# Attention and expert kernel: the f16 high half of the attention rows moves from VectorE to ScalarE, residual rows get four buffers, and projection tiles wait for their own bank alone

### What does this kernel compute?

```python
x = x + xattn(ctx_1024, layernorm(x), ...)     # x: 4 x 1024 x 256, ctx: 4 x 154 x 256
x = x + ffn(layernorm(x), ...)

def xattn(x, latents, ...):                    # 16 heads of 64
    x, lat = layer_norm(x, ...), layer_norm(latents, ...)
    q = lat @ Wq
    k, v = split(concatenate([x, lat], axis=1) @ Wkv)
    attn = softmax((q @ k.T) * 64 ** -0.5)     # for each head: 1024 x 1178
    return (attn @ v) @ Wout                   # rows of 16 * 64, back to 256

def ffn(x, ...):                               # 8 experts, hidden 1024
    expert, weight = top1(softmax(x @ Wg + bg))
    return weight * (silu(x @ W1[expert] + b1[expert]) @ W2[expert] + b2[expert])
```

### Which lines change?

ScalarE makes the high half of `att_rows` (at step 2 of the next head, or at the start of `put_out` for a batch's last head), and GpSimd's low half and the placing move from step 3 to step 6. The residual rows have four buffers in place of two; the first four are loaded ahead of the last pair's placing. A chunk waits for the chunk that last used its bank, and the projection's last parts of tiles 0 to 3 wait for none.

```diff
+def last_in_bank():
+    seen, before = {}, {}
+    for chunk, n in NUMBER.items():
+        if chunk[0] == "out" and chunk[2] in IN_ACC:
+            continue
+        before[chunk] = seen.get(n % 2, -1)
+        seen[n % 2] = n
+    return before
+
+BANK_BEFORE = last_in_bank()
...
-        x_both = sb("x_res", [P, 2 * D], F32)
-        x_res = [x_both[:, i * D:i * D + D] for i in range(2)]
+        x_four = sb("x_res", [P, 4 * D], F32)
+        x_both = x_four[:, 0:2 * D]
+        x_res = [x_four[:, i * D:i * D + D] for i in range(4)]
...
-        PLACE_STEP = 3
-        ATT_STEP = 3
+        HIGH_STEP = 2
+        LOW_STEP = 6
+        PLACE_STEP = 6
...
             def put_out(b):                                   # SyncE
+                def load(t):
+                    sp.dma_start(x_res[t], x_rows[b, :, t, :]).then_inc(res_loaded[t], 16)
+                if b + 1 < B:
+                    sp.wait_ge(zn_low, z_number(b + 1, 1, KD - 1) + 1)
+                for t in range(4):
+                    load(t)
                 place(PAIRS * (b + 1) - 1)
...
                 for t in range(NT):
-                    if t >= 2:
-                        sp.wait_ge(aux_done, NUMBER["out", b, t - 2] + 1)
-                    sp.dma_start(x_res[t % 2], x_rows[b, :, t, :]).then_inc(res_loaded[t % 2], 16)
+                    if t >= 1 and t + 3 < NT:
+                        sp.wait_ge(aux_done, NUMBER["out", b, t - 1] + 1)
+                        sp.dma_start(x_res[t - 1], x_rows[b, :, t + 3, :]).then_inc(res_loaded[t - 1], 16)
...
-                    if j == ATT_STEP and h > 0 and not closes(h - 1):      # GpSimd
+                    if j == LOW_STEP and h > 0 and not closes(h - 1):
...
+            def attended_high(h):                             # ScalarE
+                act.wait_ge(rows_taken, 2 * (h + 1))
+                at_least(act, att_placed, placed_before(h // 2))
+                nc.scalar.activation(att_of(0, h), att_rows[:, :, :], ACT.Copy).then_inc(att_high, 1)
+
             def head(h):
                 for j in range(JT):
+                    if j == HIGH_STEP and h > 0 and not closes(h - 1):
+                        attended_high(h - 1)
...
             def put_out(b):
+                attended_high(H * (b + 1) - 1)
...
-                dve.wait_ge(rows_taken, 2 * (h + 1))          # VectorE, take_rows
-                at_least(dve, att_placed, placed_before(h // 2))
-                nc.vector.tensor_copy(att_of(0, h), att_rows[:, :, :]).then_inc(att_high, 1)
...
             def produce(chunk):                               # TensorE
-                at_least(pe, aux_done, number - 1)
                 kind, g = chunk[0], chunk[1]
+                if kind != "out" or chunk[2] not in HELD:
+                    at_least(pe, aux_done, BANK_BEFORE[chunk] + 1)
```

More of the change, by code:

```diff
@@ L210 @@
 NUMBER = {chunk: n for n, chunk in enumerate(in_order())}
+HELD = range(4)
+IN_ACC = (2, 3)
+def last_in_bank():
[7 more added lines that the diff above has]
+BANK_BEFORE = last_in_bank()
 class Steps:
@@ L472, in attention @@
         att_placed = sem("att_placed")
-        res_loaded = [sem(f"res_loaded{i}") for i in range(2)]
+        res_loaded = [sem(f"res_loaded{i}") for i in range(4)]
         x2_stored = [sem(f"x2_stored{i}") for i in range(2)]
@@ L555, in attention @@
         EARLY, LATE = range(PAIRS - 1), range(PAIRS - 1, PAIRS)
-        HELD = range(4)
-        IN_ACC = (2, 3)
-        PLACE_STEP = 3
-        ATT_STEP = 3
+        HIGH_STEP = 2
+        LOW_STEP = 6
+        PLACE_STEP = 6
         def closes(h):
@@ L1133, in consume @@
                     dve.wait_ge(aux_full, number + 1)
-                    dve.wait_ge(res_loaded[t % 2], 16 * (g * (NT // 2) + t // 2 + 1))
+                    dve.wait_ge(res_loaded[t % 4], 16 * (g * (NT // 4) + t // 4 + 1))
                     at_least(dve, x2_stored[t % 2], 16 * g * (NT // 2))
-                    nc.vector.tensor_tensor(out=x2_keep[:, t, :], in0=bank[:, 0:D], in1=x_res[t % 2],
+                    nc.vector.tensor_tensor(out=x2_keep[:, t, :], in0=bank[:, 0:D], in1=x_res[t % 4],
                                             op=ALU.add).then_inc(aux_done, 1)
```

### Where does the old version spend its time?

How to read it: one execution, slowest core, us unless ns; L and a number is a source line. 1 busy time by engine, 2 the same in 40 slices (tenths; PEclk the granted TensorE clock), 3 DMA queues, 4 the chain that set the end, 5 groups by cost and what they waited for, 6 DMA issues and landing times. The chain is left out here.

```text
span 2123.1 us, 63009 instructions
## 1 busy us (share of the span) xinstructions
PE 1971.1 (93%) x25212; PEld 1324.5 (62%) x25212; DVE 1556.0 (73%) x2983; ACT 1496.8 (71%) x1970; POOL 1522.4 (72%) x878
## 2 busy tenths in 40 slices
PE   4999999999999999999999999999999998489997
PEld 1566666666666666676666666666666665357775
DVE  8777777876788888867888888677887873645554
ACT  3688877875887777858877778577777776056664
POOL 3699888984988888948888889578888887023332
PEclk8999999999999999999999999999999999799999
DMA  5332332233322222333322223223223231381110
GB/s 187 77 68 64 71 70 68 64 60 102 70 66 61 61 65 64 75 78 88 75 57 62 62 61 72 69 71 64 64 64 64 65 64 41 96 309 39 45 44 27
DMA packets 198208, 157.83 MB, mean 74 GB/s; under 512 B 113169, under 2 KB 163013, under 8 KB 196773
## 3 DMA queue, kind: packets, MB, share of 16 engines
q1 hardware_dynamic: 194181, 144.42, 28.0%
q0 software_dynamic: 3744, 9.39, 1.5%
HBM read 56.20 MB, written 26.15 MB: 39 GB/s over the span
## 5 line engine op out<-in xcount | busy, mean ns | idle before, releaser
L809 POOL TENSOR_TENSOR probs_split<-probs,probs_split 128x1024 f16<-128x1024 f32 x576 | 1229.8, 2148 | 233.7 <-ACT probs_split L919 222.9
L912 ACT ACTIVATE probs<-score 128x1024 f32<-128x1024 f32 (+1 forms) x640 | 655.4, 1024 | 356.4 <-PE score L1265 326.0
L1100 DVE TENSOR_REDUCE max_parts<-aux 128x1 f32<-128x512 f32 x1024 | 682.0, 687 | 75.4 <-PE aux L1265 67.4
L919 ACT ACTIVATE probs_split<-score 128x1024 f16<-128x1024 f32 (+1 forms) x640 | 653.9, 1022 | 0.0
L1384 PE MATMUL acc<-values,probs_split 128*128 128x65 f16 x5120 | 554.1, 193 | 10.1 <-POOL probs_split L809 9.8
L1388 PE MATMUL acc<-values,probs_split 128*128 128x64 f16 x4608 | 519.4, 194 | 0.0
L1389 PE MATMUL acc<-values,probs_split 128*128 128x65 f16 x4608 | 517.4, 192 | 0.0
L1384 PEld LDWEIGHTS acc<-values,probs_split 128*128 128x128 f16 x5120 | 461.5, 97 | 71.6 <-POOL probs_split L809 14.1
L1265 PE MATMUL aux<-k_high,q_both 128*128 128x512 f16 (+1 forms) x1536 | 458.2, 332 | 40.4 <-DVE max_parts L1100 29.4
L1265 PE MATMUL score<-q_both,k_high 128*128 128x512 f16 (+1 forms) x1280 | 483.8, 378 | 5.7 <-DMA q_max<-max_row 5.3
L1265 PE MATMUL score<-q_max,k_low 65*128 65x512 f16 (+1 forms) x1280 | 486.6, 380 | 0.0
(11 more groups left out here) (180 smaller groups left out, 2246.6 us busy)
## 6 DMA issues: line engine op xcount, KB each, us to landing
k_high<-raw SPq DMA_DIRECT2D x128, 147.2 KB, 2.5
q_both<-raw SPq DMA_DIRECT2D x128, 128.0 KB, 2.5
piece_in<-in_L_ffn_W SPq DMA_DIRECT2D x64, 256.0 KB, 3.1
halves<-piece_out SPq DMA_DIRECT2D x128, 128.0 KB, 2.4
k_low<-raw SPq DMA_DIRECT2D x64, 147.2 KB, 2.4
q_max<-raw SPq DMA_DIRECT2D x64, 128.0 KB, 2.5
w<-halves SPq DMA_DIRECT2D x16, 512.0 KB, 7.5
w<-halves SPq DMA_DIRECT2D x8, 1024.0 KB, 10.5
```

The costliest lines, as they stand in the source:

```text
L809: nc.gpsimd.tensor_tensor(out=low[0:r, :], in0=prob(h, j)[0:r, :], in1=high[0:r, :], op=ALU.subtract)\
L912: nc.scalar.activation(prob(h, j)[0:r, :], score[j % 2][0:r, :], ACT.Exp, scale=SCALE)\
L919: nc.scalar.activation(halves(h, j)[0][0:r, :], score[j % 2][0:r, :], ACT.Exp, scale=SCALE)\
L1100: nc.vector.tensor_reduce(max_parts[g % 2][:, t, c:c + 1], bank[:, :], AX.X, ALU.max)\
```

### How fast was the old version?

| | before |
|---|---|
| time, median of 3 runs | 2129.43 us (2125.11 to 2132.83) |
| the profiled execution | 2124.78 us, its span 2123.1 us, granted clock 0.98 |
| PE busy | 1971.1 us (93%) |
| DVE busy | 1556.0 us (73%) |
| ACT busy | 1496.8 us (71%) |
| POOL busy | 1522.4 us (72%) |

### Faster or slower?

Run time went down by 0.93%.

The changed kernel took 2106.52 us (median of four runs, 2105.08 to 2109.47), the kernel before 2127.27 us over its four runs (2123.42 to 2132.83). The ratio is 0.9907, 95% interval 0.9889 to 0.9925: about 20.7 us faster. The profiled execution took 2107.12 us, its span is 2105.4 us, 17.7 us under the span before.

A forecast was written before the change was run, and what follows sets the result against it. TensorE, busy 93% of the span, was taken to bound the kernel, so only its stalls give time. Batch ends 12 plus heads 6 minus GpSimd's step 1 made 17 us, from 2129 to 2112 us; range 2100 to 2124, 8 in 10.

The forecast's parts named there:

- 12 us at the batch ends: Output projection's batch ends: nearly all 9 us of residual-add waits, 2 to 3 us for the clock, 1 us at the last.
- 6 from the copy that leaves VectorE: Heads: VectorE loses a 0.43 us copy at 60 heads; 6 of TensorE's 11.5 us wait for the keys' low half goes.
- 1 for GpSimd's later step: Heads: GpSimd's subtraction moves to a later step, next to another one, priced as 1 us lost.
- TensorE's 9.1 us of waits for the residual adds: Three inner batch ends: early loads and the narrower bank wait remove nearly all 9 us of TensorE's waits.
- 2 to 3 us for the lower clock: Inner batch ends: gain added because matmuls after a stall run at a lower clock, about 1.5 us at the first.
- The 1 us for the last batch end: Last batch end, which waits for normalised rows: given 1 us of gain.
- the 25.9 us for the row maxima: Heads: TensorE's wait in 35 places, taken to stand mostly elsewhere; none of it counted as gain.
- The rival: Heads: ScalarE's copy ahead of an exponential delays scores' release 0.6 us each; 36 us lost, 2147 us; slower given 0.06.

### Why was the prediction right, and which of its terms were not?

The forecast was 2112 us, 17 us less, with 0.79 for faster. Measured: 2106.5 us, 20.7 us less. Direction and size were right. The sum had 12 us at the batch ends, which came for the reason given, and a net 5 us in the heads (6 from the copy that leaves VectorE, less 1 for GpSimd's later step). The heads gave 7.0 us in the traces, but by luck: with the subtraction at step 3 the copy's move gave 35.4 us in them, GpSimd's later step took 28.4 back, and the two errors cancelled.

**Main cause.** The gain has two parts, each run alone. Four residual buffers and waits for the own bank, with the copy left on VectorE, made the kernel 13.6 us faster (2113.54 against 2127.10 us), since TensorE no longer stands still for the residual adds at the three inner batch ends. The move of the high half to ScalarE, with GpSimd's subtraction at step 6 and nothing changed at the batch ends, made it 8.9 us faster (2118.16 us). This second part is itself a difference. With the two changes at the batch ends in both kernels, the copy's move (and the placing's to step 6), GpSimd's subtraction staying at step 3, gave 37.2 us (2113.54 to 2076.36 us), and the subtraction's move to step 6 took 30.2 of them back (2106.52 us).

**Batch ends: right.** A batch end is the output projection after 16 heads. The forecast read TensorE's 9.1 us of waits for the residual adds at the three inner ones and added 2 to 3 us for the lower clock behind the long stall. They became 13.6 us shorter in the traces. The projection's last 96 matmuls show what the clock costs; so they stood at the second and the third batch end of the kernel before:

```profile
928.05 10.65 PE L1342 MATMUL aux<-wo,att_cols 128*128 128x256 f16 x96 [1.30 <-DVE x_keep L1137]
...
1370.36 12.32 PE L1342 MATMUL aux<-wo,att_cols 128*128 128x256 f16 x96 [2.59 <-DVE x_keep L1137]
```

At the first they also took 12.32 us, behind the 2.07 us stall. The difference, 1.67 us, is a stretch at 1.2 in place of 2.4 GHz (granted clock 0.93 over the first batch end and 0.94 over the third, 1.00 over the second); twice 1.67 are 3.3 us, and about 1.2 us more were small gaps. In the changed kernel all three inner batch ends kept a granted clock of 1.00. The 1 us for the last batch end did not come: it went from 35.0 to 35.6 us, for there TensorE waits for normalised rows from VectorE (at most 2.8 us at a time before, 3.1 after), which neither a buffer nor a bank wait changes. What the forecast did not say is that both parts are needed: with own-bank waits and two buffers the time was 2114.75 us, the first batch end's stall (1.95 us) standing two tiles later, behind a late residual row; with four buffers and the old wait it was 2113.59 us, since each short projection part (0.33 us) was again tied to a VectorE add of a tile that takes 1.00 us. These two are single runs; their traces show the stalls.

**The copy that left VectorE: the mechanism was mis-read.** The forecast took 0.43 us for a copy, counted 6 of the 11.5 us that TensorE waits for the low half of the projected keys, and nothing of the 25.9 us for the row maxima, which it took to stand elsewhere. All of the 11.5 us went (with the copy moved no such wait is left, and with the VectorE copy back it stood at 11.5 us again). But a copy took 0.43 us only in most of the heads without gate work (the gate's product for a tile of the batch before, beside 24 of the 64 heads). In 22 of the 24 with gate work it took 2.37 or 2.38 us, in one 2.02 and in one 0.43. All 23 waits for the keys' low half, 0.50 us each, stood behind the 23 long copies, and in the stretches from the division of such a head to the next head's stood also 18.6 us of the waits for the row maxima; with the copy on ScalarE and the subtraction at step 3 these were 3.4 us. The step that failed is the reading of one row as the price of 60: the 24 stretches became 33.7 us shorter (647.6 to 613.9 us), 1.4 us each, where the forecast had 6 us for all. Two rows of the kernel before show the cause, GpSimd's tiles and the copy beside them:

```profile
647.71 6.59 POOL L809 TENSOR_TENSOR probs_split<-probs,probs_split 128x1024 f16<-128x1024 f32 x3 [2.81 <-ACT probs_split L919]
...
652.21 2.37 DVE L1170 CAST att_half<-att_rows 128x512 f16<-128x512 f32 x1
```

GpSimd's third tile ended at 654.30, and the copy at 654.58, and the row maxima behind it began only then. The copies of 0.43 us came first as a rule: the one at 524.22 us began 0.06 us before a GpSimd tile, and that tile then took 2.35 us in place of 2.13. The Trainium skill ("SBUF — State Buffer", section "Who interferes with whom") says that VectorE and GpSimd share one pair of ports, that a VectorE copy or cast in a two-port mode, or an operation with two SBUF inputs, needs it, and that the one that comes second is fully blocked for the whole instruction. The trace agrees: the same copy took 0.43 us when it came first and up to 2.38 us when it came second, and then it ended 0.28 us after GpSimd's tile.

**GpSimd's later step: the term with the wrong size.** The forecast priced it at 1 us in all. It cost about 30 us. With GpSimd's low half of the attention rows put back from step 6 to step 3 and nothing else changed, the kernel took 2076.36 us, 30.2 us less than the changed kernel, 28.4 us of it in the heads. At step 6 the subtraction of 1.17 us stands ahead of two of GpSimd's tiles; VectorE's own low half, of the last key tile of a head, begins while the second of them runs, and ends 1.07 us after it. The mean of that VectorE operation rose from 1.38 us to 2.25 us, and with step 3 it was 1.65 us. The row maxima behind it came late, and TensorE waited for them 41.1 us (between 200 and 1750 us) in place of 25.9, and 15.1 us with step 3. The forecast looked for the price on GpSimd, which had room, and it fell on the engine beside it.

**The rival did not come.** The strongest way to the other side was that ScalarE's copy ahead of an exponential costs TensorE 0.6 us in every head. The copy takes 0.63 us, ScalarE's busy time rose by 32.7 us, and its idle time ahead of the exponentials fell from 356 to 320 us (for scores alone from 326 to 312). With the subtraction at step 3 and the copy still on ScalarE, most heads of the first batch took 24.98 to 25.01 us, where the shortest before took 24.87: at most 0.1 us, and not 0.6.

Between the profiled executions the span fell by 17.7 us, while the stretch from the first head's end to the last head's fell by 20.6 us. The part up to the first head's end took 2.0 us more (95.8 to 97.8 us) and that behind the last head's 0.9; the former lay between 94.9 and 98.9 us over the profiled kernels, in no order that the changes explain.

### What carries over to other kernels?

Before an operation is moved in GpSimd's order, look at which VectorE operations on SBUF run when GpSimd's work then ends, and not only at whether GpSimd has room: one constant was worth 30 us here, more than the whole change. Where one shape's duration has two values in the trace (0.43 and 2.37 us), price it by its total and find what it waits for. A buffer and a wait that bound the same stall are tried together: alone they gave 4.2 and 5.2 of 13.6 us at the batch ends.

### What did the runs show of the hardware?

A VectorE operation on SBUF that began while a GpSimd tensor operation ran mostly ended a fixed time after it: the 32x1024 subtraction 1.07 or 1.08 us (61 of 64 in the changed kernel), and the 128x512 copy to f16 0.28 or 0.29 us (26 of 26 in the kernel before). The profile shows the held time as busy time of VectorE and not as a wait. The end of GpSimd's operation did not always free it: the subtraction of the changed kernel's last head began 0.18 us before a GpSimd subtraction ended, and took 5.42 us, until 1.08 us after the two tiles behind that subtraction. VectorE's reductions from PSUM kept their 0.69 us beside the same GpSimd tiles. By the same section of the Trainium skill a reduction never contends, and the trace agrees with 0.69 us.

A fall of the clock in the projection cost nearly the same each time: its last 96 matmuls took 12.2 or 12.3 us in place of 10.65. How long a stall brings it was not settled by its length. The clock fell behind stalls of 2.07 and 2.59 us in the kernel before and stayed behind 1.30; with the move to ScalarE alone it stayed behind 1.89 us and fell behind 1.60; and with four buffers and the old wait it fell at the second batch end, where no stall was over 1.00 us, and stayed at the third, whose stalls were the same. In the kernel before the first batch end had 2.76 us of waits and became 4.9 us shorter without them.
